# One-hots from the whole rank in one half-precision operation, and a new order of the first expert tiles

**Profiler page.** How to read it: one execution, slowest core, us unless ns; L and a number is a source line. 1 busy time by engine, 2 the same in 40 slices (tenths; PEclk the granted TensorE clock), 3 DMA queues, 4 the chain that set the end, 5 groups by cost and what they waited for, 6 DMA issues and landing times.

```text
span 54.3 us, 1508 instructions
## 1 busy us (share of the span) xinstructions
PE 45.9 (85%) x477; PEld 43.4 (80%) x477; DVE 33.9 (62%) x184; ACT 20.2 (37%) x73; POOL 28.0 (52%) x55
## 2 busy tenths in 40 slices
PE   1999979999999997959978999999999999984000
PEld 1999768899999995949948999999999897973000
DVE  0009898446489699797973859996674576372000
ACT  4602446679366101009304363255145154500000
POOL 4700778000005901590966777477777775574720
PEclk9999999999999999999999999999999999999995
DMA  0399359999999969308522212237751221001110
GB/s 0 96 288 211 35 107 411 326 297 357 396 320 294 296 258 381 106 0 236 157 52 52 52 52 64 62 98 239 249 165 52 59 66 51 27 27 45 37 46 18
DMA packets 9290, 8.26 MB, mean 152 GB/s; under 512 B 1428, under 2 KB 7199, under 8 KB 9277
## 3 DMA queue, kind: packets, MB, share of 16 engines
q1 hardware_dynamic: 7784, 6.10, 37.5%
q0 software_dynamic: 608, 1.16, 8.3%
q10 hardware_dynamic: 885, 0.84, 4.5%
HBM read 6.22 MB, written 1.22 MB: 137 GB/s over the span
## 4 chain that ended last, share of the span: by engine, by line
PE 46%; DVE 16%; issue 10%; DVEq 7%; DMA 6%; POOL 4%; SPq 3%; ACT 2%; POOLq 0%; ACTq 0%
PE bank L1005 12%; PE bank L1039 9%; DMA bq_sb<-in_L_xattn_bq 6%; DVEq L210 5%; PE bank L890 4%; PE bank L979 4%; PE bank L931 4%; DVE lo_hot L695 2%; POOL out L370 2%; DVE top_at L646 2%; DVE hT L781 2%; POOL rstd L319 2%; PE bank L996 2%; PE bank L937 2%; PE bank L884 2%
## 5 line engine op out<-in xcount | busy, mean ns | idle before, releaser
L854 PE MATMUL bank<-ones_bf 128*128 128x128 bf16 x164 | 12.1, 239 | 1.2 <-POOL ones_bf L299 1.2
L854 PEld LDWEIGHTS bank<-ones_bf 128*128 128x128 bf16 x164 | 11.2, 109 | 1.2 <-POOL ones_bf L299 1.2
L370 POOL DMA_INDIRECT out<-y_sb,dst_row x10 | 9.9, 989 | 4.5 <-issue 2.4
L1039 PE MATMUL bank<-w_sb,hT 128*128 128x128 f32 (+1 forms) x80 | 10.9, 278 | 0.3
L365 POOL DMA_INDIRECT gat<-token_rows,src_row x9 | 8.9, 988 | 4.2 <-issue 2.1
L1039 PEld LDWEIGHTS bank<-w_sb,hT 128*128 128x128 f32 x80 | 9.8, 191 | 0.7 <-issue 0.7
L319 POOL TENSOR_TENSOR rstd<-varp,half 128x4 f32<-128x4 f32 x4 | 4.1, 1032 | 11.2 <-DVE varp L612 7.6
L781 DVE TENSOR_SCALAR hT<-bank,b1T 128x128 f32<-128x128 f32 x20 | 6.1, 344 | 3.8 <-PE bank L1005 3.1
L1005 PE MATMUL bank<-xsT,w_sb 128*128 128x128 f32 x56 | 7.3, 277 | 0.4 <-ACT xsT L479 0.4
L1005 PEld LDWEIGHTS bank<-xsT,w_sb 128*128 128x128 f32 x56 | 6.8, 192 | 0.5 <-ACT xsT L479 0.5
L485 ACT ACTIVATE hT<-bank,b1T 128x128 f32<-128x128 f32 x20 | 6.3, 367 | 2.4 <-PE bank L1005 1.5
(11 more groups left out here) (154 smaller groups left out, 71.8 us busy)
## 6 DMA issues: line engine op xcount, KB each, us to landing
w_sb<-in_L_ffn_w SPq DMA_DIRECT2D x9, 256.0 KB, 7.4
w_sb<-in_L_ffn_w SPq DMA_DIRECT2D x1, 1024.0 KB, 8.5
w_sb<-in_L_ffn_w SPq DMA_DIRECT2D x1, 768.0 KB, 5.0
w_more<-w_sb SPq DMA_DIRECT2D x3, 256.0 KB, 2.7
token_rows<-rows ACTq DMA_DIRECT2D x2, 276.0 KB, 5.0
x_sb<-in_x SPq DMA_DIRECT2D x2, 256.0 KB, 3.7
b_wide<-in_L_ffn_b SPq DMA_DIRECT2D x1, 512.0 KB, 8.1
out<-y_sb,dst_row POOLq DMA_INDIRECT x10, 2.5
```

Of the source, the lines that this page charges most:

```text
L370: pool.indirect_dma_start(out_dram, bass.IndirectOffsetOnAxis(dst_row[:, j:j + 1], 0), y_sb[:, j, :], None, bounds_check=N - 1, oob_is_err ...
L854: pe.matmul(to[:, 0:P], ones_bf[:, :], ones_bf[:, :], start=True, stop=True)
L1039: ins = pe.matmul(y_bank[j % 2][:, 0:D], hT[:, j % 2, c], w2_of(j, e, c), start=c == 0, stop=c == C - 1)
```

**Starting point.**

| | before |
|---|---|
| median of 3 runs | 56.03 us (55.92 to 56.46) |
| the profiled execution | 56.02 us |
| its span | 54.3 us |
| PE (matmul) busy | 45.9 us, 85% |
| DVE (VectorE) busy | 33.9 us, 62% |
| ACT (ScalarE) busy | 20.2 us, 37% |
| POOL (GpSimd) busy | 28.0 us, 52% |
| granted TensorE clock, mean | 0.988 of full speed |

**Task.**

```python
x = x + attention(layernorm(x), ctx)              # (2, 512, 128)
n = layernorm(x).reshape(1024, 128)
scores = softmax(n @ gate_w + gate_b)             # 8 experts
wf = top-2 scores at their experts, 0 elsewhere
out = zeros
for i in range(8):
    wi = wf[:, i:i+1]
    y = relu(n * wi @ w1[i] + b1[i]) @ w2[i] + b2[i]
    out = where(wi > 0, y, out)                   # the higher expert wins
x = x + out
```

**Change tried.** The rank goes to half precision (`rank16`), and one operation compares it, for all eight columns, with the numbers 0 to 127. A rank of 128 or more matches nothing, so no mask is needed for own tiles. The late tiles get one-hots of their own from the low bits (`lo16`), later. Seven operations on VectorE and one on GpSimd that made `lo_hot` are gone, as are `own_token` and `own`. The subtraction `zd` goes to GpSimd. The arithmetic for the late tiles (`tile_of`, `hit`) stands ahead of the scaling of tile 0's rows, and `hit_scale` is made together with `hit_token`. TensorE runs tile 1's first layer, and then the late tiles' products in one go, ahead of tile 0's second layer. The idle products behind the ranks go from 28 to 14, those behind the own product from 6 to 2.

```diff
+        WARM_START, WARM_CTX, WARM_WQ, WARM_ROUTER, WARM_RANK, WARM_OWN, WARM_HOME = 28, 9, 5, 80, 14, 2, 8
 GpSimd
-            for tensor, pattern, base, step_p in ((lo_iota, [[1, P]], 0, 0), ...
+            for tensor, pattern, base, step_p in ((slot_iota, [[1, P], [0, T]], 0, 0), ...
+            pool.wait_ge(top_ready, T)
+            pool.tensor_tensor(zd[:, :, :], top[:, :, :], top[:, :, 0].unsqueeze(2).to_broadcast([P, T, 8]),
+                               ALU.subtract).then_inc(zd_ready, 1)
...
-            pool.wait_ge(lo_ready, 1)
-            for t in range(T - POOL_HOT, T):
-                ins = pool.tensor_scalar(lo_hot[:, t, :], lo_iota[:, :], lo[:, t:t + 1], None, ALU.is_equal)
-            ins.then_inc(pool_hot_ready, 1)
 ScalarE
-            act.wait_ge(own_ready, 1)
-            act.wait_ge(dve_hot_ready, 1)
-            act.wait_ge(pool_hot_ready, 1)
+            act.wait_ge(chosen_first_ready, 1)
+            act.wait_ge(own_hot_ready, 1)
             for t in ACT_HOME:
-                act.mul(home_hot[:, t, :], lo_hot[:, t, :], own[:, t, 0:1]).then_inc(act_home_ready, 1)
+                act.mul(home_hot[:, t, :], own_hot[:, :, t], chosen_first[:, t:t + 1]).then_inc(act_home_ready, 1)
...
-                if j == 0:
-                    relu_half(0)
-                    copy_xsT(1)
-                elif j + 1 < T:
+                if j + 1 < T:
                     copy_xsT(j + 1)
                     relu_half(j)
 VectorE
-            dve.tensor_tensor(zd[:, :, :], top[:, :, :], over_e(top[:, :, 0], 8), ALU.subtract).then_inc(zd_ready, 1)
...
+            dve.tensor_scalar(chosen_first[:, :], pick[:, :], 1.0, None, ALU.is_equal).then_inc(chosen_first_ready, 1)
...
-                rtok_at = step(dve.tensor_reduce(rtok[:, :], r3[:, :, :], AX_X, ALU.add))
+                rank_at = step(dve.tensor_reduce(rank16[:, :], r3[:, :, :], AX_X, ALU.add))
+            settled(rank_at)
+            dve.tensor_tensor(own_hot[:, :, :], slot_iota[:, :, :], over_t(rank16[:, :], P), ALU.is_equal).then_inc(own_hot_ready, 1)
+            rtok_at = step(dve.tensor_copy(rtok[:, :], rank16[:, :]))
+            own_tile_at = step(dve.tensor_scalar(own_tile[:, :], pick[:, :], -1.0, None, ALU.add))
             settled(rtok_at)
-            dve.tensor_single_scalar(lo[:, :], rtok[:, :], P - 1, ALU.bitwise_and).then_inc(lo_ready, 1)
-            dve.wait_ge(chosen_token_ready, 1)
-            dve.scalar_tensor_tensor(out=own_token[:, :, :], in0=over_e(rtok[:, :], S), scalar=float(P), in1=chosen_token[:, :, :],
-                                     op0=ALU.is_lt, op1=ALU.mult).then_inc(own_token_ready, 1)
-            for t in range(T - POOL_HOT):
-                ins = dve.tensor_scalar(lo_hot[:, t, :], lo_iota[:, :], lo[:, t:t + 1], None, ALU.is_equal)
-            ins.then_inc(dve_hot_ready, 1)
-            dve.scalar_tensor_tensor(out=own[:, :, :], in0=over_e(rtok[:, :], S), scalar=float(P), in1=chosen[:, 0:T, 1:],
-                                     op0=ALU.is_lt, op1=ALU.mult).then_inc(own_ready, 1)
+            hi_at = step(dve.tensor_single_scalar(hi[:, :], rtok[:, :], P.bit_length() - 1, ALU.arith_shift_right))
...
+            settled(moved_at)
+            tile_at = step(dve.tensor_tensor(tile_of[:, :], from_own[:, :], moved[:, :], ALU.add))
+            settled(tile_at)
+            hit_at = step(dve.tensor_tensor(hit[:, :, :], over_e(tile_of[:, :], T), over_t(j_iota[:, :]), ALU.is_equal))
...
             def late_hits():
                 settled(hit_at)
+                step(dve.tensor_tensor(late_hot[:, :, :], slot_iota[:, :, :], over_t(lo16[:, :], P), ALU.is_equal))
                 dve.tensor_tensor(hit_token[:, :, :], hit[:, :, :], over_e(token[:, :], T), ALU.mult).then_inc(hit_token_ready, 1)
+                dve.tensor_tensor(hit_scale[:, :, :, :], hit[:, :, :].unsqueeze(2).to_broadcast([P, T, 3, T]),
+                                  scale_part[:, :, :].unsqueeze(3).to_broadcast([P, T, 3, T]), ALU.mult).then_inc(hit_scale_ready, 1)
...
                 if j == 0:
                     scale_rows(1)
                     relu_half(0)
-                    late_rows()
+                    late_hits()
                 elif j == 1:
                     scale_rows(2)
+                    late_rows()
+                    relu_half(1)
                     late_goals()
+                    late_table()
                     dve.wait_ge(xsT_ps, 2)
                     scale_rows(3)
-                    relu_half(1)
-                    late_table()
 TensorE
             for t in range(T):
-                ins = pe.matmul(own_slot, lo_hot[:, t, :], own_token[:, t], start=t == 0, stop=t == T - 1)
+                ins = pe.matmul(own_slot, own_hot[:, :, t], chosen_token[:, t], start=t == 0, stop=t == T - 1)
...
                     ins = pe.matmul(y_bank[j % 2][:, 0:D], hT[:, j % 2, c], w2_of(j, e, c), start=c == 0, stop=c == C - 1)
-                    if j == 0 and c == HALF - 1:
-                        turn_x(1)
...
                 if j == 0:
                     turn_x(0)
                     layer1(0)
+                    turn_x(1)
+                elif j == 1:
+                    layer1(1)
                     late_slots()
+                    turn_x(2)
                     layer2(0)
-                    late_scales()
-                elif j == 1:
-                    turn_x(2)
-                    layer1(1)
```

More of the change, by code:

```diff
@@ L85, in xattn_moe_kernel @@
         half = sb("half", [P, I])
-        lo_iota = sb("lo_iota", [P, P], F16)
+        slot_iota = sb("slot_iota", [P, P, T], F16)
         e_iota = sb("e_iota", [P, E])
@@ L125, in xattn_moe_kernel @@
         moved = sb("moved", [P, T])
-        chosen_token, own_token = sb("chosen_token", [P, T, S], F16), sb("own_token", [P, T, S], F16)
-        own, own_scale = sb("own", [P, T, S]), sb("own_scale", [P, T, 3, S], BF16)
+        chosen_token, chosen_first = sb("chosen_token", [P, T, S], F16), sb("chosen_first", [P, T])
+        rank16, lo16 = sb("rank16", [P, T], F16), sb("lo16", [P, T], F16)
+        own_hot, late_hot = sb("own_hot", [P, P, T], F16), sb("late_hot", [P, P, T], F16)
+        own_scale = sb("own_scale", [P, T, 3, S], BF16)
         hit, hit_token = sb("hit", [P, T, T]), sb("hit_token", [P, T, T], F16)
@@ L131, in xattn_moe_kernel @@
         slot_scale = sb("slot_scale", [P, J])
-        lo_hot = sb("lo_hot", [P, T, P], F16)
         src_row, dst_row = sb("src_row", [P, J], U32), sb("dst_row", [P, J], U32)
@@ L167, in xattn_moe_kernel @@
         pick_ready, weight_ready, esum_ready = sem("pick_ready"), sem("weight_ready"), sem("esum_ready")
-        lo_ready, dve_hot_ready, pool_hot_ready = sem("lo_ready"), sem("dve_hot_ready"), sem("pool_hot_ready")
+        top_ready, own_hot_ready, chosen_first_ready = sem("top_ready"), sem("own_hot_ready"), sem("chosen_first_ready")
         chosen_ready, rank_ps, chosen_token_ready, scale_ready, parts_ready = (sem(n) for n in (
@@ L171, in xattn_moe_kernel @@
         rows_stored = sem("rows_stored")
[L172 to L175, removed]
+        own_ps, own_scale_ready, own_scale_ps = (sem(n) for n in ("own_ps", "own_scale_ready", "own_scale_ps"))
+        hit_token_ready, hit_scale_ready, late_ps = (sem(n) for n in ("hit_token_ready", "hit_scale_ready", "late_ps"))
         src_ready, dst_ready, table_ready = sem("src_ready"), sem("dst_ready"), sem("table_ready")
         late_src_ready = sem("late_src_ready")
-        own_ready, act_home_ready, dve_home_ready, home_ps = (sem(n) for n in (
-            "own_ready", "act_home_ready", "dve_home_ready", "home_ps"))
+        act_home_ready, dve_home_ready, home_ps = (sem(n) for n in ("act_home_ready", "dve_home_ready", "home_ps"))
         gathered = [sem(f"gathered{k}") for k in range(RING)]
@@ L228, in xattn_moe_kernel @@
         HALF = C // 2
-        POOL_HOT = 1
         def landed(j):
@@ L239, in xattn_moe_kernel @@
         late_slot, late_slot_scale = bank[1][:, 0:T], bank[1][:, T:4 * T].rearrange("p (k j) -> p k j", k=3)
-        WARM_START, WARM_CTX, WARM_WQ, WARM_ROUTER, WARM_RANK, WARM_OWN, WARM_HOME = 28, 9, 5, 80, 28, 6, 8
+        WARM_START, WARM_CTX, WARM_WQ, WARM_ROUTER, WARM_RANK, WARM_OWN, WARM_HOME = 28, 9, 5, 80, 14, 2, 8
         block = ctx.enter_context(nc.Block())
@@ L328, in _ @@
             pool.memset(chosen[:, T, :], 0.0)
-            for tensor, pattern, base, step_p in ((lo_iota, [[1, P]], 0, 0), (e_iota, [[1, E]], 0, 0), (j_iota, [[1, T]], S, 0),
+            for tensor, pattern, base, step_p in ((slot_iota, [[1, P], [0, T]], 0, 0), (e_iota, [[1, E]], 0, 0), (j_iota, [[1, T]], S, 0),
                                                   (j_less_e, [[1, T], [-1, E]], S - 1, 0), (thr, [[P, T]], P, 0),
                                                   (token, [[SQ, B], [1, I]], 1, I)):
-                at = (tensor[:, :, :] if tensor is j_less_e else
+                at = (tensor[:, :, :] if tensor is j_less_e or tensor is slot_iota else
```

(68 more changed lines are left out.)

**Effect.** Run time went up by 2.7%.

The changed kernel took 57.97 us in the median of 7 runs (57.61 to 59.34), beside 56.4 us for the kernel before on the same chip; the ratio is 1.0271, with a 95% interval from 1.0226 to 1.0317. It is slower by 2.7%, about 1.5 us.

A forecast was written before the change was run, and what follows sets the result against it. One thread bounds it: VectorE behind the ranks, tile 0's product, then TensorE. Start 1.1 us earlier, 0.2 lost, scaling 0.9 earlier, 0.3 to 0.5 given back: likeliest 0.5 us gained, 55.5 us; range 54.9 to 56.4.

The forecast's parts named there:

- The forecast's own slow case: Both comparisons on VectorE go one element per step: 0.35 us won, 0.8 lost, 56.5 us; fast pace held likelier, three to one.
- The thread of VectorE behind the ranks: From ranks to experts, VectorE, tile 0's product, then TensorE bound the time; one comparison replaces 1.7 us, start 1.1 us earlier.
- two elements per step: Pace of VectorE's 128x1024 half-precision comparison: estimated 0.6 us, start 1.1 us earlier; held likelier, three to one.
- the 1.15 for one: VectorE's comparison at one element per step: about 1.15 us, start 0.55 us earlier; three to one against.
- the subtraction of the maxima: Counted as 0.14 us taken off VectorE's thread behind the ranks, within the 1.7 us removed.
- The arithmetic for the late tiles ahead of the scaling: VectorE does it before scaling tile 0's rows: 0.2 us lost, so the scaling comes 0.9 us earlier.
- Strided reads: TensorE and ScalarE reading the one-hots with a step would push towards slower; no size given.
- the strongest way to the other side: Both comparisons at one element per step: 0.35 us won, 0.8 us lost, time 56.5 us.
- The new order: Behind tile 0's scaling, TensorE's gap at tile 1's turn and waits for VectorE: 0.3 to 0.5 us lost, 0.8 if slow.

**Why the prediction was wrong.**

The forecast was 55.5 us, faster by 0.5 us; measured were 57.97 us, slower by 2.7%. **The main cause is the layout of the new one-hots: TensorE reads them as weights with a step of eight half-precision elements, at 165 to 168 ns a load instead of 96, and with VectorE's reads this costs about 1.15 us by the traces.** With the one-hots laid out without gaps, and the pace of the comparison kept (each rank written twice, pairs compared), the kernel took 1.0019 times the time before (0.9987 to 1.0051) instead of 1.0271, 1.4 us less; 0.45 us of that, by the traces, is the constant of the comparison, which is written faster in that layout. The second cause is the new order of the tiles: with the order alone put back the ratio was 1.0137, and with layout and order both put back 0.9835 (0.9778 to 0.9892). The forecast's own slow case, 56.5 us, lay just above its range of 54.9 to 56.4 us, and the measured time lies above both.

The marks of the traces, as intervals in us (each is the difference of two starts). The ranks are marked where VectorE begins to reduce them; the own product is that of the one-hots by token numbers on TensorE; the scaling of tile 0's rows is VectorE's; the turn of tile 3 is its transpose on TensorE, which both orders pass with the same work done. The strided row is the changed kernel with the idle products of before (28 and 6), whose clock stayed at full speed:

| kernel | first normalization to the ranks | ranks to the own product | ranks to the scaling of tile 0's rows | from there to the turn of tile 3 |
|---|---|---|---|---|
| before | 15.56 | 1.91 | 5.00 | 5.69 |
| changed, strided | 16.04 | 1.11 | 4.97 | 7.04 |
| without gaps | 15.59 | 1.07 | 4.27 | 6.55 |
| strided, old order | 16.04 | 1.00 | 4.92 | 6.15 |
| without gaps, old order | 15.58 | 1.12 | 4.34 | 5.69 |

Point by point:

- **The thread of VectorE behind the ranks sets the pace, and one comparison replaces seven.** Right. It took 0.69 us, near the estimate of 0.6 for two elements per step and far from the 1.15 for one. The way to the own product fell by 0.8 to 0.9 us; 1.1 was forecast. Part of what is missing is the subtraction of the maxima, which the prediction took off this thread with 0.14 us although it stands ahead of the ranks: without it the operation behind it still starts 0.19 us after the one before it (21.35 to 21.54), as it did with it (20.64 to 20.84). The subtraction had filled a wait for a result, and taking it out freed nothing.

- **The arithmetic for the late tiles ahead of the scaling costs 0.2 us.** About right: without gaps the stretch from the own product to the scaling is 3.20 us against 3.09, so 0.1 us was lost and the scaling came 0.73 us earlier (5.00 to 4.27). 0.9 was forecast.

- **Strided reads.** This is the step that failed. The prediction named them in one sentence, after the strongest way to the other side, and gave them no price; neither the sum nor the upper end of the range held them. A load of weights took 165 to 168 ns with the step and 96 without, eight loads 0.6 us instead of 0.3, in four groups that TensorE all has to pass; ScalarE's products took 514 ns instead of 390. From the own product to the scaling that is 0.66 us (3.86 against 3.20; in the old order, with the same idle products in both kernels, 3.92 against 3.22): two groups of loads stand one behind the other there, and between them VectorE's two products with the one-hots, 0.57 us instead of 0.47. That takes away nearly all of the comparison's gain; behind the scaling, in the late products, it is 0.49 us more (7.04 against 6.55). Together 1.15 us. ScalarE's part is hidden: the twelve home products, which read what it makes, ran at 1.65 us, as before, in the trace whose clock held. The Trainium skill says on the page "SBUF — State Buffer", in the section "Door 1: The DMA port swizzle", that SBUF is read in lines of 16 bytes and that every access that goes to a new line pays. The loads agree, 168 ns against 96 at a step of just 16 bytes; the same paragraph counts eight elements of two bytes as a stride that is still free, and there the measurement decides against it.

- **The new order costs 0.3 to 0.5 us.** The mechanism was right, the size was not: 0.86 us without gaps (6.55 against 5.69) and 0.89 with the step (7.04 against 6.15). Between the first layer of tile 0 and the turn of tile 3 TensorE had no pause before; in the new order the load of weights stands idle for 0.59 us until ScalarE has evicted tile 1's turned rows, and for 0.20 us until VectorE has scaled tile 2's rows, which stand behind the late comparison and the late tokens (both waits in the kernel without gaps). The windows (length, then busy time of PE and PEld) from the start of tile 0's first layer to the turn of tile 3, of the kernel before:

```profile
28.67:33.14 4.47, 4.47 (x50) 4.45 (x51) 2.93 (x14) 1.78 (x6) 3.56 (x4) 1.00 0.26 63
```

and of the kernel without gaps, in the new order:

```profile
28.08:33.41 5.33, 4.87 (x50) 4.49 (x51) 4.18 (x18) 1.59 (x6) 4.11 (x5) 1.00 0.26 61
```

  The same load work (4.45 and 4.49 us) is spread over 0.86 us more. The old order had put tile 0's second layer and the late products into those gaps.

- **What the prediction did not see: the constant.** `slot_iota`, the numbers that the ranks are compared with, has eight times the elements of its forerunner, and GpSimd writes it while VectorE normalizes. The second four normalizations took 2.43 us in the changed kernel, 2.30 in the traced one with more idle products, 1.74 with the shorter write of the layout without gaps, and 1.11 with the constant written afterwards. By the traces the ranks come 0.47 us later for the strided write (22.86 against 22.39, from the same start at 6.82), and not measurably later for the shorter one (15.58 us from the first normalization to the ranks, 15.54 with the constant written afterwards). The times do not resolve the 0.47 us: 1.0260 (1.0208 to 1.0311) with the constant moved, against 1.0271.

The sum for the strided row: 0.48 us lost up to the ranks, 0.03 won up to the scaling, 1.35 lost behind it, 1.8 us in all; its span is 1.8 us longer than that of the kernel before (56.1 against 54.3).

- **The clock.** In the profiled execution of the changed kernel the granted clock was 0.73 of full speed from 24.2 to 29.3 us, and twelve home products took 2.87 us instead of 1.65. With the idle products of before the profiled execution kept 1.00 there, but the median stayed at 58.01 us, so the fall is not what makes the ratio. What brings it about stays open. With the few idle products of the change, it also fell in the profile with the constant moved (0.62 from 24 to 26 us, 0.53 from 26 to 28); it stayed at 1.00 over that stretch without gaps, and with the step in the old order, in one profile each.

**What to carry to other kernels.**

A layout that makes its writer fast has to be priced at every reader too: here one operation won 0.8 us up to the own product, and the readers, four groups of weight loads with a step of 16 bytes above all, gave back 1.15. Writing each value twice and comparing in pairs kept the fast pace and a layout without gaps. Before an instruction is pulled ahead of another, look at what filled the wait between them: the old order had no pause on TensorE between tile 0's first layer and the turn of tile 3, and new waits of 0.59 and 0.20 us there make most of the 0.86 us lost.

**What the runs showed of the hardware.**

A comparison of 128x1024 half-precision values took 0.69 us both when the rank was repeated as rows of eight and when it came in pairs, with a step of zero between the pairs.

GpSimd and VectorE held each other up: with the constant written afterwards, the second four normalizations took 1.11 us instead of 2.43. Of all eight normalizations in the changed kernel (duration: least, median, most in ns) one took 1,748 ns:

```profile
L541 DVE TENSOR_SCALAR xn<-x_sb,mv,rstd x8: 340/385/1748, 7.0 to 10.3; 128x128 f32<-128x128 f32 x8
```

That is the time of the one constant beside it, 1.63 us, and a little more. The other way round, an operation of GpSimd on 128x8 that took 0.20 us in the kernel before took 0.70 us beside the comparison. The Trainium skill says on the page "SBUF — State Buffer", in the section "Who interferes with whom", that VectorE's second pair of ports is shared with GpSimd, and that in VectorE's two-port modes whichever issues first holds the pair for a whole instruction, while the other waits; the 1,748 ns agree.
